# A recommendation model's forward pass: the prologue's order of loads, splits and lookups re-planned

## What was changed

- SyncE: the large part of W1 (1.5 MB) is loaded ahead of pieces 8 to 13, where it came behind them. The load of tile 1's indices for the own fields moves to ScalarE's queue.
- The high parts of the first 14 pieces go by turns into six PSUM banks where there were two; the four added ones are those of `pw`, used once the title's weights of tile 0 are made.
- TensorE: the title's matmuls of tile 0 are cut into four stages with copies of high parts behind each. The lookups of own fields 0 and 1 for tile 1, and the first two title products of tile 1, are done ahead of the transposes of tile 0.
- VectorE: tile 0 has a schedule of its own, in which the subtractions of the last 14 pieces stand in groups of one and two between other work, where they stood in groups of five, five and four. The first lookup of tile 1 comes ahead of tile 0's scaling.
- ScalarE: its one-hots of tile 1 come behind the copy of tile 0's title sums; the high parts of the last 14 pieces are spread in groups of two, four, four and four.

The core of the diff ("..." where lines are left out):

```diff
-EARLY = JS * FROM.count(1)
+EARLY = 2 * JS
...
+FIRST_STAGES = [range(n * HI // 4, (n + 1) * HI // 4) for n in range(4)]
...
-        high_p = [pt[0][:].rearrange("p k n -> p (k n)")[:, 0:CW], pf[:, 0:CW]]
+        spare = [pt[0][:].rearrange("p k n -> p (k n)")[:, 0:CW], pf[:, 0:CW]]
+        spare += [pw[:, b, 0:CW] for b in range(BANKS)]
+
+        HIGH_IN = [0, 1, 0, 1] + [(0, 2, 3, 4, 5)[n % 5] for n in range(EARLY - 4)]
+        high_p = [spare[b] for b in HIGH_IN]
...
-            for n in range(EARLY_SLOTS, EARLY_SLOTS + 2):
-                load_piece(n)
-            sp.wait_ge(q_written, 16)
-            load_q(1, 1)
-            for n in range(EARLY_SLOTS + 2, EARLY):
-                load_piece(n)
             sp.dma_start(w1_sb[:, 0:KB - 1, :],
                          w1[0:(KB - 1) * P, :].rearrange("(k p) n -> p k n", p=P)).then_inc(weights_loaded, 16)
+            for n in range(EARLY_SLOTS, EARLY):
+                load_piece(n)
...
+            sp.wait_ge(q_written, 16)
             load_q(2, 0)
             reload_words(1)
...
-            one_hots(0, 0, [2])
-            for n in range(0, 2):
-                subtract_high(n)
-            one_hots(0, 0, [3])
-            for n in range(2, 6):
-                subtract_high(n)
+            one_hots(0, 0, [2, 3])
+            split(0, 2)
             one_hots(0, 1, [0])
-            for n in range(6, 10):
-                subtract_high(n)
+            split(2, JS)
             dve.wait_ge(own_constants_loaded, 48)
             nc.vector.tensor_copy(q_of_p, q_of[:]).then_inc(constants_moved, 1)
             dve.wait_ge(constants_moved, 1)
             dve.wait_ge(q_loaded[1], 16)
             own_one_hots(1, 1, 0)
+            split(JS, EARLY)
             one_hots(0, 1, [1])
-            for n in range(10, EARLY):
-                subtract_high(n)
+            look_up(1, 1, 0)
...
+            def first_tile():
+
+                fields(0, 0, prepared=True)
+                split(EARLY, EARLY + 2)
+                one_hots(0, 1, [2])
+                split(EARLY + 2, EARLY + 4)
+                look_up(1, 1, 1)
+                words(1)
+                split(EARLY + 4, EARLY + 6)
+                one_hots(0, 1, [3])
+                split(EARLY + 6, EARLY + 8)
+                spread_words(1)
+                split(EARLY + 8, EARLY + 10)
+                second_bias(0, ph2, h2_summed, 1)
+                one_hots(1, 0, [0])
+                split(EARLY + 10, EARLY + 12)
+                dve.wait_ge(q_loaded[0], 16)
+                own_one_hots(2, 0, 0)
+                split(EARLY + 12, EARLY + 13)
+                one_hots(1, 0, [1])
+                split(EARLY + 13, EARLY + 14)
+
+            first_tile()
+            tile(0, 1)
...
-                products(t + 1, 0)
-                fold_title(t)
-                candidates(t + 1, 0, A_STAGES[0])
-                products(t + 1, 1)
-
-                if isinstance(t, int) and t == 0:
+                ahead = isinstance(t, int) and t == 0
+                if ahead:
                     pe.wait_ge(weights_loaded, WEIGHTS)
+                else:
+                    products(t + 1, 0)
+                    fold_title(t)
+                    candidates(t + 1, 0, A_STAGES[0])
+                    products(t + 1, 1)
...
-                candidates(t + 1, 0, A_STAGES[1])
+                if not ahead:
+                    candidates(t + 1, 0, A_STAGES[1])
...
-                candidates(t + 1, 1, range(JS))
+                if not ahead:
+                    candidates(t + 1, 1, range(JS))
...
-                if n > 1:
-
-                    pe.wait_ge(rest_ready, n - 1)
-                nc.tensor.matmul(high_p[n % 2], pass_on[:], own_high[k][:, j, :], start=True,
+                if HIGH_IN[n] in HIGH_IN[:n]:
+
+                    pe.wait_ge(rest_ready, max(m for m in range(n) if HIGH_IN[m] == HIGH_IN[n]) + 1)
+                nc.tensor.matmul(high_p[n], pass_on[:], own_high[k][:, j, :], start=True,
                                  stop=True).then_inc(high_moved, 1)
...
-            products(0, 0)
-            products(0, 1)
+            for c in range(3):
+                products(0, c)
             for n in range(0, 2):
                 move_high(n)
-            products(0, 2)
-            for n in range(2, 6):
-                move_high(n)
             products(0, 3)
-            for n in range(6, EARLY):
+            for n in range(2, 4):
                 move_high(n)
             pe.wait_ge(title_loaded, 32)
-            title(0, range(HI))
+            for blocks, pieces in zip(FIRST_STAGES, [range(4, 7), range(7, 9), range(9, 11), range(11, EARLY)]):
+                title(0, blocks)
+                for n in pieces:
+                    move_high(n)
+
+            candidates(1, 0, range(JS))
+
+            pe.wait_ge(rest_ready, EARLY)
+            products(1, 0)
+            fold_title(0)
+            products(1, 1)
+            candidates(1, 1, range(JS))
...
-                high_parts(0, LATE_SLOTS)
+                high_parts(2, 6)
...
-            for c, pieces in enumerate([range(0, 2), range(2, 6), range(6, 8), range(8, EARLY)]):
+            for c, pieces in enumerate([[], range(0, 2), range(2, 4), range(4, EARLY)]):
                 weights(0, c)
                 if c == 0:
 
                     act.wait_ge(q_step, 7)
                     act.dma_start(q_rows[0, :, :], own_q[:]).then_inc(q_written, 16)
+                if c == 2:
+                    act.wait_ge(q_written, 16)
+                    act.dma_start(q_row[1][:], q_rows[:, OWN:2 * OWN, :].to_broadcast([P, OWN, P])
+                                  ).then_inc(q_loaded[1], 16)
                 for n in pieces:
                     high_part(n)
+            title_groups(0)
             act.wait_ge(own_constants_loaded, 48)
             own_one_hots(1, 1, 1)
-            title_groups(0)
             tile(0, 0)
```

More of the change, by code:

```diff
@@ L530, in subtract_high @@
                     dve.wait_ge(high_moved, n + 1)
-                    high = high_p[n % 2]
+                    high = high_p[n]
                 else:
@@ L536, in subtract_high, with split @@
                                         ALU.subtract).then_inc(rest_ready, 1)
+            def split(a, b):
+                for n in range(a, b):
+                    subtract_high(n)
             def own_rows():
@@ L672, in tile @@
                 t = 2 * u + s
[L673 to L678, removed]
                 fields(u, s, prepared=True)
@@ L682, in tile @@
                 look_up(t + 1, 1 - s, 0)
-                split(0, LATE_SLOTS)
-                if not splitting:
-                    own_one_hots(t + 1, 1 - s, 2)
+                own_one_hots(t + 1, 1 - s, 2)
                 if s == 0:
@@ L688, in tile @@
                 one_hots(u + s, 1 - s, [3])
-                split(LATE_SLOTS, 2 * LATE_SLOTS)
                 if s == 0:
@@ L692, in tile @@
                 look_up(t + 1, 1 - s, 1)
-                if not splitting:
-                    own_one_hots(t + 1, 1 - s, 3)
+                own_one_hots(t + 1, 1 - s, 3)
                 second_bias(t, ph2, h2_summed, t + 1)
                 one_hots(u + 1, s, [0])
-                split(2 * LATE_SLOTS, 2 * JS)
-                if not splitting:
-                    look_up(t + 1, 1 - s, 2)
+                look_up(t + 1, 1 - s, 2)
                 dve.wait_ge(q_loaded[s], 16 * (u + 1 + s))
@@ L702, in tile @@
                 one_hots(u + 1, s, [1])
[L703 to L707, removed]
+                look_up(t + 1, 1 - s, 3)
+            def first_tile():
[20 more added lines that the diff above has]
+            tile(0, 1)
             with dve.Fori(1, PAIRS - 1) as u:
@@ L777, in candidates @@
                     if isinstance(t, int) and t == FROM[k]:
-                        pe.wait_ge(rest_ready, max(EARLY, (k + 1) * JS))
+                        pe.wait_ge(rest_ready, (k + 1) * JS)
                     pe.wait_ge(picked_ready, looked_up_ahead(t) + k + 1)
@@ L977, in tile, with high_parts @@
                 t = 2 * u + s
+                def high_parts(a, b):
+                    if isinstance(t, int) and t == 0:
+                        for n in range(EARLY + a, EARLY + b):
+                            high_part(n)
                 weights(t + 1, 0, [0])
@@ L981, in tile @@
                 weights(t + 1, 1, [0])
+                high_parts(0, 2)
                 act.wait_ge(transposed, 2 * t + 1)
@@ L1010, in tile @@
                 weights(t + 1, 2)
-                high_parts(LATE_SLOTS, 2 * LATE_SLOTS)
+                high_parts(6, 10)
                 weights(t + 1, 3)
-                high_parts(2 * LATE_SLOTS, 2 * JS)
+                high_parts(10, 2 * JS)
                 second_sum(t)
```

## The program it belongs to

```python
idx = Xi[:, :, 0]                                      # (2048, 26), each below V = 12500
fm_first_order = first_tables[f_idx, idx] * Xv
emb = second_tables[f_idx, idx] * Xv[:, :, None]       # (2048, 26, 32)
fm_second_order = 0.5 * (jnp.sum(emb, axis=1) ** 2 - jnp.sum(emb * emb, axis=1))
title_emb = jnp.sum(title_table[title_feature] * title_value[:, :, None], axis=1)   # 20 words of 6250
video_emb = video_feature @ video_W.T + video_b
deep_emb = jnp.concatenate([emb.reshape(B, F * E), title_emb, video_emb], axis=1)
x = relu(relu(deep_emb @ W1 + b1) @ W2 + b2)           # 896 -> 512 -> 256
total = sum(fm_first_order) + sum(fm_second_order) + sum(x) + bias[0]
```

## Baseline

| | us |
|---|---|
| median of three runs | 467.81 (466.91 to 468.07) |
| time of the profiled execution | 468.68 |
| its span in the profile | 466.9 |
| TensorE busy | 431.1 (92%) |
| GpSimd busy | 342.9 (73%) |
| VectorE busy | 375.1 (80%) |
| ScalarE busy | 243.0 (52%) |

### Its profile

One profiled execution on the slowest core, in us unless ns is written; L12 is line 12 of the kernel. 1 busy time (PEld: TensorE's weight loads), 2 busy tenths in 40 slices (PEclk: granted clock), 3 DMA queues, 4 the chain that ended last, 5 costly groups with the idle time before them and its releaser, 6 DMA issues.

```text
span 466.9 us, 13894 instructions
## 1 busy us (share of the span) xinstructions
PE 431.1 (92%) x5606; PEld 369.4 (79%) x5606; DVE 375.1 (80%) x635; ACT 243.0 (52%) x541; POOL 342.9 (73%) x363
## 2 busy tenths in 40 slices
PE   0659966999999999999999999999999999999997
PEld 0228855889898888989888798888979888898976
DVE  6995986598986898798977799877987979878732
ACT  1874845427283653718365272745627184562823
POOL 5775787777777777777777777777777777777772
PEclk9758987999999999999999999999999999999999
DMA  6796531111112111111101111121111111011110
GB/s 198 250 267 194 145 74 14 17 38 14 27 15 40 15 18 20 14 36 14 25 13 18 32 13 26 13 36 15 13 24 15 36 13 26 13 13 15 14 16 7
DMA packets 24343, 21.04 MB, mean 45 GB/s; under 512 B 8784, under 2 KB 23168, under 8 KB 24192
## 3 DMA queue, kind: packets, MB, share of 16 engines
q1 hardware_dynamic: 12608, 14.60, 10.5%
q0 software_dynamic: 11488, 6.09, 9.9%
q10 hardware_dynamic: 224, 0.03, 0.0%
HBM read 20.67 MB, written 0.02 MB: 44 GB/s over the span
## 4 chain that ended last, share of the span: by engine, by line
POOL 68%; issue 23%; PE 7%; DMA 1%; DVE 0%; ACT 0%; POOLq 0%; ACTq 0%; DVEq 0%
POOL rows L399 68%; PE pw L803 1%; PE pt L834 1%; PE pf L783 1%; PE pf L784 1%; PE pt L760 1%; DMA rows<-in_table,fslot 0%; PE pt L842 0%; DMA fbase<-in_field_base 0%; PE pf L874 0%; ACT xt L973 0%; PE pw L748 0%; DVE scaled L602 0%; PE pt L825 0%; PE pf L796 0%
## 5 line engine op out<-in xcount | busy, mean ns | idle before, releaser
L399 POOL DMA_INDIRECT rows<-in_table,fslot x359 | 342.7, 955 | 115.0 <-issue 111.7
L783 PE MATMUL pf<-own_high,q_hot 128*128 128x462 f32 x399 | 158.5, 397 | 2.3 <-DVE q_hot L564 2.3
L784 PE MATMUL pf<-own_rest,q_hot 128*128 128x462 f32 x399 | 149.7, 375 | 0.0
L928 ACT ACTIVATE weight<-pw 128x784 f32<-128x784 f32 x128 | 106.4, 866 | 35.5 <-PE pw L748 34.4
L834 PEld LDWEIGHTS pt<-xt,w_sb 128*128 128x128 f32 x840 | 97.8, 193 | 1.3
L834 PE MATMUL pt<-xt,w_sb 128*128 128x128 f32 x840 | 98.3, 277 | 0.0
L783 PEld LDWEIGHTS pf<-own_high,q_hot 128*128 128x128 f32 x399 | 75.9, 190 | 16.4 <-issue 5.4
L784 PEld LDWEIGHTS pf<-own_rest,q_hot 128*128 128x128 f32 x399 | 76.2, 191 | 7.7
L520 DVE TENSOR_TENSOR lo_hot<-lo,beside 128x2048 bf16<-128x2048 bf16 x64 | 77.6, 1212 | 0.0
L574 DVE SCALAR_TENSOR_TENSOR picked<-cand_of,ocand,pf 128x462 f32<-128x462 f32 x57 | 39.4, 691 | 36.1 <-PE pf L784 36.0
L936 ACT ACTIVATE title_sums<-pt 128x128 f32<-128x128 f32 x16 | 4.4, 276 | 109.6 <-PE pt L760 109.6
(11 more groups left out here) (125 smaller groups left out, 316.2 us busy)
## 6 DMA issues: line engine op xcount, KB each, us to landing
rows<-in_table,fslot POOLq DMA_INDIRECT x359, 2.4
piece<-in_own_table SPq DMA_DIRECT2D x10, 231.0 KB, 3.7
q_row<-q_rows SPq DMA_DIRECT2D x15, 128.0 KB
xt<-in_own_table SPq DMA_DIRECT2D x7, 231.0 KB, 3.9
w_sb<-in_w SPq DMA_DIRECT2D x1, 1536.0 KB
h<-in_own_table SPq DMA_DIRECT2D x6, 231.0 KB
weight<-in_video_t SPq DMA_DIRECT2D x1, 1024.0 KB
scaled<-in_own_table SPq DMA_DIRECT2D x4, 231.0 KB, 4.7
```

What stands on the lines that cost most here:

```text
L399: pool.indirect_dma_start(out=rows[s][:, f, :], out_offset=None, in_=table, in_offset=bass.IndirectOffsetOnAxis(ap=fslot[s][:, f:f + 1], a ...
L783: nc.tensor.matmul(pcand, hot[:, j, :], own_high[k][:, j, :], start=(j == 0), stop=False)
L784: last = nc.tensor.matmul(pcand, hot[:, j, :], own_rest[k][:, j, :], start=False, stop=(j == JS - 1))
L928: nc.scalar.activation(weight[:, :, first_item:first_item + n * GI].rearrange("p h (n i) -> p i h n", i=GI), pw[:, 2 * half:2 * half + 2, ...
```

## On the chip

The edit hardly moved the run time (-0.42%).

The kernel after takes 465.48 us (median of five runs, 465.37 to 466.92); its ratio to the kernel before is 0.9958, 95% interval 0.9944 to 0.9972. The profiled run after is the longest of the five, 466.92 us with a span of 465.1; the profiled run before, 468.68 us, lies 0.87 above its median too. So the two traces differ by 1.8 us where the medians differ by 2.3.

What follows compares the result with a forecast made beforehand. The prediction took GpSimd's gathers to bound the kernel, with TensorE slaved to them. From 467.8 us it took 2.0 us for the long gap and 0.2 us for the long gather, giving 465.6 us, range 462.8 to 469.0.

Steps and rivals of the forecast that it cites:

- What bounds the kernel: Whole kernel: GpSimd's 359 gathers of 955 ns with 111.7 us of gaps set the pace; TensorE, 92% busy, follows them.
- The re-planned work of TensorE and VectorE: Prologue: shorter, but the gain falls into VectorE's 5.37 us wait for tile 1's rows, so worth about nothing.
- that term: Gather gap of 2.96 us at full DMA engines: W1 moved into the dip at 20 to 25 us removes some 2.0 us.
- theory A: Follow-up theory on descriptor room: 28 gathers fill 4096 bytes, the 29th waits for landings; 4608 bytes save 2.7 us.
- The rival that was priced at 470.5 us: Gather stream: W1 keeps DMA engines full, a second equal gap adds 2.7 us; slower by over 0.3% had chance 0.17.
- The second term: Gather of 2.97 us beside the late pieces' subtractions, which stay in smaller groups: 0.2 us counted of 2.03 us excess.

## Afterwards

### Why the prediction was right

The prediction was 465.6 us, and the measured time 465.48 us. That the two lie 0.1 us apart is in part luck: the change measured 2.3 us in one comparison and 2.9 in another, and the gap that it shortens differed by 1.3 us between two runs of one kernel.

**What bounds the kernel: right.** The prediction held that GpSimd's 359 gathers set the end and that TensorE, though 92% busy, follows them. In nine traces of eight kernels, with spans from 462.5 to 466.9 us, the span ends 9.5 to 9.7 us after the last gather begins, whatever was changed on the other engines.

**The re-planned work of TensorE and VectorE: right that it is worth about nothing by itself.** With the one long gap taken away by more room for descriptors, the kernel before took 464.37 us and the kernel after 464.48, ratios of 0.9922 and 0.9919 to the kernel before, each within about 0.002. The reason that the prediction gave, VectorE's wait for the rows of tile 1, held in the first trace after (3.46 us idle, and TensorE 4.6 us behind it). In the second VectorE came without a wait, and the end was still set by the gathers, 9.6 us behind the last one.

**The main cause: W1's place shortens one gap in the stream of gathers.** With W1's 1.5 MB moved back behind pieces 8 to 13 and nothing else undone, the kernel took 468.47 us, 1.0005 of the kernel before (interval 0.9996 to 1.0014), where the kernel after took 465.38 in the same comparison, and the gap was 4.26 us. With W1 ahead, it fills a pause: the DMA engines' share at 20 to 25 us is 0.98 and 0.79 in two traces after, against 0.63 before and 0.46 with W1 put back, and there is less left to move when the gap comes, with a share at 35 to 38 us of 0.88 and 0.89 in two traces after against 1.12 before and 1.08 with W1 put back. The gap was 2.96 us before and 2.35 and 1.09 in two traces after. With W1 put back it was longer than before, so the rest of the change seems to lengthen it; W1 moved alone in the kernel before was not run. Nor does the share in one stretch give the gap's length: with pieces 4 to 13 in two PSUM banks it was 0.85 at 35 to 38 us, and the gap 2.83 us.

**The size of that term: 2.0 us forecast, 2.3 to 2.9 measured by the medians.** Against the kernel before in the same comparison the change saved 2.3 us (467.81 to 465.48) and 2.9 (468.24 to 465.38). Taking the gap away altogether saved 3.2 us in the kernel before (467.58 to 464.37) and 0.9 in the kernel after (465.38 to 464.48), which leaves the same 2.3 for the gap. The two first traces alone would have said 0.6: the gap differs from run to run, and the first profile after was of its longest run.

**What the gap is: a step that the prediction had only half.** It took the gap for one that full DMA engines make (share 1.11 at 35 to 40 us). The runs show one more condition, the room of 4096 bytes a partition that the program sets aside for GpSimd's descriptors: in all seven traces with 4096 bytes the gap stands before the 29th gather, 1.09 to 4.26 us long. With 4608 bytes the 29th followed its predecessor by the usual 0.30 us, with the DMA engines as full (share 1.09), and the kernel before fell to 464.37 us. That 28 gathers use the room up is what theory A makes of this; no trace shows how full the room is.

When the wait ends is seen against VectorE's scaling of tile 0, which waits until the 26 gathers of that tile have landed. The kernel before, the kernel after, the kernel with W1 put back, and the kernel before with 4608 bytes:

```profile
41.11 1.02 DVE L602 TENSOR_TENSOR scaled<-rows,beside 128x832 f32<-128x832 f32 x1 [4.81 <-DMA rows<-in_table,fslot]
40.66 1.02 DVE L608 TENSOR_TENSOR scaled<-rows,beside 128x832 f32<-128x832 f32 x1 [0.80 <-DMA rows<-in_table,fslot]
42.60 1.02 DVE L608 TENSOR_TENSOR scaled<-rows,beside 128x832 f32<-128x832 f32 x1 [3.70 <-DMA rows<-in_table,fslot]
41.61 1.02 DVE L602 TENSOR_TENSOR scaled<-rows,beside 128x832 f32<-128x832 f32 x1 [5.07 <-DMA rows<-in_table,fslot]
```

In the first three the 29th gather began at 41.89, 41.43 and 43.38 us, which is 0.78, 0.77 and 0.78 us after those landings; with the subtractions in groups of five, five and four again (40.21 and 40.99) and with one operand of them in PSUM (41.60 and 42.38) it was 0.78 too. In the last one, with more room, it began at 39.37 us, 2.2 us ahead of them. So in these five the gap ended when at least 26 of the 28 gathers ahead of it had landed, and the later they had landed (40.21, 40.66, 41.11, 41.60 and 42.60 us), the longer the gap was (1.89, 2.35, 2.96, 3.36 and 4.26 us). Why the 29th does not begin after the first few of these landings is not shown.

**The rival that was priced at 470.5 us: it did not come.** Its price lay outside the stated range, which ended at 469.0. The fear was that W1 in the pause keeps the engines full and adds a second gap. The engines were full from 10 to 25 us in the first trace after (shares of 1.01, 1.06 and 0.98), but only 17 gathers had begun by 25 us, and behind the first gather no gap but the one was longer than 0.32 us in either trace after.

**The second term, the gathers beside the subtractions: small as forecast, too small to measure, with the operand that counts now shown.** The prediction gave 0.2 us to the smaller groups of subtractions. No run shows this term apart from nothing: the medians with the gap removed differ by 0.11 us the other way. With five, five and four together again the kernel took 466.41 us, a ratio of 0.9964 to the kernel before where the kernel after had 0.9958 and 0.9947; its spread (465.02 to 466.78) overlaps that kernel's, and its trace has no gather longer than 1.40 us. What makes these gathers long is that both operands of the subtraction lie in SBUF: with one in PSUM (and the rests of those 14 pieces left unreduced) every gather beside the 14 late subtractions took 0.94 or 0.95 us, and the kernel before fell by 1.8 us to 465.82 us. In the eight other traces 45 of the 51 gathers that began beside one of them took 0.98 to 1.40 us, once 2.97, and six took 0.94 or 0.95. In the first trace after, six of the long gathers ended 0.81 or 0.82 us behind the end of the subtraction beside which they began. One of 1.02 us, at 57.65 us, ended 0.82 us behind a copy of VectorE with one operand (`part`), so long gathers stand beside other work than subtractions too; how a gather is held up is in no trace. The single gather of 2.97 us in the one trace before, which the prediction read as part of every run, came back in no other trace, so why it was so long stays open.

**What may also matter and was not foreseen: the banks.** With two PSUM banks in place of five for pieces 4 to 13 the kernel took 467.06 us, a ratio of 0.9982 to the kernel before (interval 0.9967 to 0.9996) where the kernel after had 0.9958 and 0.9947. Its gap was 2.83 us, and the span ended the same 9.5 us behind the last gather. So more banks seem to help by the gap too, not by TensorE's own time, and the prediction's "about nothing" for the re-planned work then holds only where the gap is away. This rests on small differences of medians and one trace; which transfer the banks move is not shown.

### What to carry to other kernels

Where one engine issues a stream that never waits for the others, read the start of its last item: the time behind it may be fixed (here 9.5 to 9.7 us in nine traces), and a change is worth what it does to the gaps of that stream. Look for the one gap that is unlike the rest, count the items up to it, and try the size of the queue or room behind it before re-planning other engines; here 512 more bytes a partition were worth 3.2 us, more than the re-planned prologue with its 2.3 to 2.9. And profile a kernel twice before a trace is taken for its median: here two traces of one kernel lay 2.2 us apart.

### What the runs showed of the hardware

- With 4096 bytes a partition for GpSimd's descriptors, seven of seven traces have one wait before the 29th gather (1.09 to 4.26 us), with 4608 bytes none of two, while the DMA engines were full or nearly so in all nine (share 0.97 to 1.15 at 38 to 41 us). Behind the 29th gather, with a DMA share of 0.13 from 100 to 440 us, no gap was longer than 0.31 us in any of them.
- With the gap there, the 29th gather began 0.77 to 0.78 us after the 26 gathers of tile 0 had landed, in all five traces in which VectorE's wait shows that landing.
- Of 51 GpSimd gathers that started beside a late VectorE subtraction with both operands in SBUF, in eight traces, 45 took 0.98 to 1.40 us, once 2.97, and six took 0.94 or 0.95 all the same. Beside the same subtractions with one operand in PSUM they took 0.94 or 0.95 us, in one trace.
- The same kernel's gap was 2.35 us in one run and 1.09 in another, and the times of these two runs lay 2.2 us apart, with no change in the program.
